# A light-work lane split in two, and the first attention's query and key copies dealt to three engines

### What is the reference?

```python
attn = softmax(einsum('bqhd,bkhd->bhqk', q, k) * scale)          # layers 0, 2, 3
aff  = where(cond_adj > 0, einsum('bnhd,bmhd->bnhm', qh, kh) / sqrt(dh), NEG) + label_bias
w    = softmax(aff); out = einsum('bnhf,hgf->bnhg', einsum('bnhm,bmf->bnhf', w, kv), Wout)   # layer 1, per d
```

### Which lines change?

1. **Two light lanes.** `SIDE`, the phases `edges` and `layer1`, now advances beside a main lane that holds all other light phases. The main lane is no longer a list: whenever a phase ends, the most urgent one that can start is taken (`urgency`, `next_light`), a norm together with the phase it feeds. `layer1` starts only while no MLP and no norm "0b" or "3b" is under way. The lanes have a PSUM bank each (`W_BANK_OF`).
2. **Steps moved.** `edges` begins 24 ticks into the first attention, the transpose of the maxima in layer 0 stands a step earlier, `STACK_TICKS` is 12, the projection is cut in three chunks of which the first comes two steps before the attention's end, and `v` of `qkv` stands three steps behind `qk`.
3. **Queries and keys of layer 0.** The 32 banks of `gv` are copied to f32 by DVE (even) and ACT (odd), and cast to bf16 by POOL.
4. **Layer 1's values.** The value operand keeps the 8 columns per head that are not zero: 32 columns instead of 128 for each of four row blocks, both directions summed in PSUM, so two results per batch (`y1`) instead of four.
5. The clearing of the stacked operands is done in two halves, each behind the heads that it overwrites, the values of layer 0 wait for `w0` alone, and `edges` for `wbias`.

The planner's steps, worked out from `schedule()`: the list had 446 steps and has 422. The step at which an attention's first scores stand:

| | (0,0) | (0,1) | (0,2) | (0,3) | (2,0) | (2,1) | (2,2) | (2,3) | (3,0) | (3,1) | (3,2) | (3,3) |
|---|---|---|---|---|---|---|---|---|---|---|---|---|
| before | 8 | 40 | 72 | 104 | 144 | 182 | 227 | 258 | 289 | 320 | 351 | 382 |
| now | 9 | 41 | 73 | 105 | 136 | 167 | 198 | 233 | 264 | 295 | 326 | 357 |

`edges` lay in steps 14 to 39 and lies in 32 to 63. `qkv` of (2,3) lies in steps 217 to 221, that of (3,0) in 242 to 246, of (3,2) in 302 to 306.

The diff, cut to its core:

```diff
-LIGHT = before(0, 0) + before(0, 1) + [("late mods",)] + [("edges", b) for b in range(B)]
-for _n, _a in enumerate(ATTENTIONS):
-    LIGHT += before(*ATTENTIONS[_n + ROOMS]) if _n + ROOMS < len(ATTENTIONS) else []
-    LIGHT += [("project", *_a)] + after(*_a)
-FM_TICK = 5
+LIGHT = sorted([("late mods",)] + [(name, b) for name in ("edges", "layer1") for b in range(B)]
...
+               + [("mlp", layer, b) for layer in (0, 3) for b in range(B)], key=urgency)
+FM_TICK = 6
+PROJECT_CHUNKS = {0: [(0, 3), (3, 6), (6, 8)], 2: [(0, 2), (2, 3), (3, 4)], 3: [(0, 2), (2, 3), (3, 4)]}
+PROJECT_EARLY = 2
-STACK_TICKS = 18
+STACK_TICKS = 12
...
+    def next_light():
+        latest = next(reversed([p for p in ticks if p in LIGHT and p not in SIDE]), None)
+        if latest and latest not in ended:
+            return latest
+        if latest and latest[0] == "norm" and latest[1] in FEEDS:
+            return (*FEEDS[latest[1]], latest[2])
+        return next((p for p in LIGHT if p not in ended and p not in SIDE and p[0] not in ("qkv", "mlp") and can_start(p)), None)
...
-            phase = next((p for p in LIGHT if p not in ended), None)
-            if phase and (phase in ticks or can_start(phase)) and (turn == 0 or phase in begun or phase not in ticks):
+            phase = next_light()
+            if phase and (turn == 0 or phase in begun or phase not in ticks):
+                tick(phase)
+            phase = next((p for p in SIDE if p not in ended), None)
+            if turn == 0 and phase and (phase in ticks or can_start(phase)):
                 tick(phase)
...
+SIDE_KEYS = ("nz", "sf", "q1", "kv1", "y1", "s1", "wT", "qw")
+W_BANK_OF = {key: int(key[0] in SIDE_KEYS or (key[0] == "ff" and key[2] == 1)) for key in WORK}
...
 # POOL, gv
+                    for n in range(H // 2):
+                        yield
+                        pool.wait_ge((g_by_dve, g_by_act)[n % 2], H // 4 * b + n // 2 + 1)
+                        nc.gpsimd.tensor_copy(qk0b[:, b % ROOMS, n], qk0[:, b % ROOMS, n]).then_inc(gb_ready, 1)
...
 # ACT, gv
-                        act.wait_ge(g_ready, H // 2 * b + n + 1)
-                        nc.scalar.copy(qk0b[:, b % ROOMS, n], qk0[:, b % ROOMS, n]).then_inc(gb_ready, 1)
+                        if n % 2:
+                            act.wait_ge(g_full, H // 2 * b + n + 1)
+                            nc.scalar.copy(qk0[:, b % ROOMS, n], s_bank("G", n, b).rearrange(
+                                "p (s t) -> p s t", s=2)).then_inc(g_by_act, 1)
...
 # PE, layer1
-                            for c in range(4):
-                                ins = nc.tensor.matmul(bank(key)[:, 0:128], vbd[:, d, c, :],
-                                                       wT[:, w % 2, c * 128:(c + 1) * 128],
-                                                       start=(c == 0), stop=(c == 3))
+                            for d in range(2):
+                                for c in range(4):
+                                    ins = nc.tensor.matmul(bank(key)[32 * c:32 * (c + 1), 0:128], vbd[:, d, c, :],
+                                                           wT[:, d, c * 128:(c + 1) * 128],
+                                                           start=(d == 0), stop=(d == 1))
```

More of the change, by code:

```diff
@@ L109, with urgency @@
-STACK_TICKS = 18
+FEEDS = {"0b": ("mlp", 0), "2a": ("qkv", 2), "3a": ("qkv", 3), "3b": ("mlp", 3)}
+NEEDS = {"0b": ("project", 0), "2a": ("layer1",), "2b": ("project", 2), "3a": ("norm", "2b"), "3b": ("project", 3)}
+def urgency(phase):
+    name, *args = phase
+    if name == "norm" and args[0] == "0a":
+        return 0 if args[1] < ROOMS else 4
+    if name in ("project", "norm") and args[0] != "3b":
+        return {"project": 1, "2b": 2, "2a": 3, "3a": 3, "0b": 5}[name if name == "project" else args[0]]
+    return {"edges": 6, "late mods": 7, "layer1": 5, "norm": 8, "qkv": 9, "mlp": 9}[name]
@@ L110 @@
+PROJECT_EARLY = 2
+TICKS = {"late mods": 2, "norm": FM_TICK + 2, "edges": 8, "gv": H // 2 + 2 * NT + 1, "attention": 2 * STEPS, "project": len(PROJECT_CHUNKS[0]) + 1,
+         "mlp": Y_TICK + 2, "layer1": L1_START + L1_TICKS, "qkv": 5}
+STACK_TICKS = 12
 EXTRA_EVERY = 4
@@ L120, in pt_slot, with mT_step_of @@
 def pt_slot(u):
-    return u % PT_RING if u < FIRST_LATE else (u - FIRST_LATE) % PT_LATE_RING
+    return u % PT_RING if u < FIRST_LATE else (u - FIRST_LATE + PT_RING) % PT_LATE_RING
 def pt_before(u):
     return next((v for v in range(u - 1, -1, -1) if pt_slot(v) == pt_slot(u)), None)
[L129 to L152, removed]
+SIDE = [("edges", b) for b in range(B)] + [("layer1", b) for b in range(B)]
+def mT_step_of(layer, group):
+    return GH * (group + 1) - (layer == 0)
 SCORE_TICKS = 2 * H - 1
+EDGE_TICKS = 24
 def schedule():
@@ L213, in walk @@
     for heavy, light in SCHEDULE:
-        for phase in light[:1] + heavy + light[1:] if light_first else heavy + light:
+        once = list(dict.fromkeys(light))
+        for phase in once + heavy + light[len(once):] if light_first else heavy + light:
             if phase not in going:
@@ L233, in turned_heads, with mT_step, x_before, x_after @@
     return [n, n + 1] if 0 <= n < H and n % 2 == 0 else []
-def mT_step(i):
-    return next((g for g in range(GROUPS) if mT_step_of(g) == i), None)
+def mT_step(layer, i):
+    return next((g for g in range(GROUPS) if mT_step_of(layer, g) == i), None)
 SCHEDULE = schedule()
+LIGHT_ORDER = list(dict.fromkeys(phase for _, light in SCHEDULE for phase in light))
+NORMS = [p for p in LIGHT_ORDER if p[0] == "norm"]
+NORMS_TO_H = [p for p in NORMS if p[1] != "2b"]
+ENDED_ORDER = list(dict.fromkeys(phase for _, light in SCHEDULE[::-1] for phase in light[::-1]))[::-1]
+X_UPDATES = [p for p in ENDED_ORDER if p[0] in ("project", "mlp", "layer1") or p[:2] == ("norm", "2b")]
+QKVS = [p for p in LIGHT_ORDER if p[0] == "qkv"]
+MLPS = [p for p in LIGHT_ORDER if p[0] == "mlp"]
+def x_before(phase):
+    earlier = [p for p in ENDED_ORDER[:ENDED_ORDER.index(phase)] if p in X_UPDATES and p[-1] == phase[-1]]
+    return X_UPDATES.index(earlier[-1]) + 1 if earlier else 0
+def x_after(*phase):
+    return X_UPDATES.index(phase) + 1
+def h_after(name, b):
+    return NORMS_TO_H.index(("norm", name, b)) + 1
 def s_plan():
@@ L844, in _ @@
                 nc.gpsimd.memset(wpad[3][:], 0.0).then_inc(pads_zero, 1)
-                walk(dict(attention=attention, norm=norm, layer1=layer1, qkv=qkv), light_first=True)
+                walk(dict(gv=gv, attention=attention, norm=norm, layer1=layer1, qkv=qkv), light_first=True)
             @block.scalar
@@ L892, in attention @@
                         yield
-                        g = mT_step(i)
+                        g = mT_step(layer, i)
                         if g is not None:
@@ L1536, in project @@
                          else wpad[layer])
-                    for c in range(chunks):
-                        ins = nc.tensor.matmul(bank(key)[:, 0:T], w[:, c, :], oT[:, b % ROOMS, c, :],
-                                               start=(c == 0), stop=(c == chunks - 1))
-                    done(ins, key)
-                    yield
+                    for first, last in PROJECT_CHUNKS[layer]:
+                        pe.wait_ge(o_done, O_BASE[layer, b] + last)
+                        for c in range(first, last):
+                            ins = nc.tensor.matmul(bank(key)[:, 0:T], w[:, c, :], oT[:, b % ROOMS, c, :],
+                                                   start=(c == 0), stop=(c == chunks - 1))
+                        if last == chunks:
+                            done(ins, key)
+                        yield
                 def mlp(layer, b):
@@ L1650, in qkv @@
                     done(ins, key)
+                    for _ in range(3):
+                        yield
                     key = ("v", layer, b)
```

306 lines of the change are left out of this document (172 added, 134 removed).

### What did one profiled run look like?

One profiled execution on the slowest core, in us unless ns is written; L12 is line 12 of the kernel. 1 busy time (PEld: TensorE's weight loads), 2 busy tenths in 40 slices (PEclk: granted clock), 3 DMA queues, 4 the chain that ended last, 5 costly groups with the idle time before them and its releaser, 6 DMA issues. The chain is left out here.

```text
span 549.1 us, 9302 instructions
## 1 busy us (share of the span) xinstructions
PE 434.4 (79%) x3196; PEld 283.1 (52%) x3196; DVE 316.5 (58%) x854; ACT 282.0 (51%) x597; POOL 177.9 (32%) x226
## 2 busy tenths in 40 slices
PE   2885888889898988888978868847887768877865
PEld 2552354556465555555566536424444556756643
DVE  2478774435754366543556585737767676575621
ACT  2322354374453645527444845623756655767653
POOL 2901221231623217562566252302222322231200
PEclk9988899999999999989988988976889998999996
DMA  8914200000000000013001300223030313040000
GB/s 248 219 9 46 31 1 1 1 1 1 0 1 2 2 0 1 2 34 82 1 1 35 82 0 2 63 69 96 20 87 27 99 33 91 1 106 30 2 11 10
DMA packets 33014, 21.24 MB, mean 39 GB/s; under 512 B 22472, under 2 KB 31048, under 8 KB 31432
## 3 DMA queue, kind: packets, MB, share of 16 engines
q1 hardware_dynamic: 32968, 20.65, 15.7%
HBM read 16.97 MB, written 3.67 MB: 38 GB/s over the span
## 5 line engine op out<-in xcount | busy, mean ns | idle before, releaser
L911 ACT ACTIVATE pt<-psum 128x512 f32<-128x512 f32 (+1 forms) x192 | 106.0, 556 | 91.0 <-PE psum L1450 40.5
L1080 DVE TENSOR_REDUCE negm<-psum 128x2 f32<-128x512 f32 x128 | 84.4, 685 | 36.6 <-PE psum L1398 19.0
L707 POOL TENSOR_TENSOR pairsum<-pt 128x256 f32<-128x256 f32 x64 | 46.7, 730 | 152.5 <-ACT pt L911 151.7
L718 POOL COPY big<-mT 32x1024 bf16<-32x1024 bf16 x32 | 33.4, 1043 | 115.0 <-ACT mT L903 114.5
L1426 PE MATMUL psum<-big 128*128 128x256 bf16 (+1 forms) x256 | 50.8, 268 | 12.0 <-POOL big L718 9.7
L1077 DVE TENSOR_REDUCE negm<-psum 128x3 f32<-128x384 f32 x64 | 35.2, 554 | 20.4 <-PE psum L1386 20.0
L1445 PE MATMUL psum<-big 64*128 64x256 f32 x256 | 40.5, 408 | 2.9 <-ACT pt L911 2.9
L1121 DVE TENSOR_TENSOR oT<-psum,rden 128x256 f32<-128x256 f32 x64 | 26.7, 418 | 26.8 <-ACT rden L927 23.9
L1349 PE MATMUL psum<-hT,pt 128*128 128x256 f32 x128 | 36.8, 422 | 1.6 <-DVE pt L1049 0.8
L1007 DVE SCALAR_TENSOR_TENSOR xT<-psum,mods_all,xb 128x256 f32<-128x256 f32 x20 | 9.7, 484 | 48.4 <-PE psum L1538 31.5
L1474 PE MATMUL psum<-pt,room 128*64 128x256 f32 x256 | 36.5, 408 | 0.0
(11 more groups left out here) (184 smaller groups left out, 902.4 us busy)
## 6 DMA issues: line engine op xcount, KB each, us to landing
big<-scratch SPq DMA_DIRECT2D x48, 192.0 KB
scratch<-room SPq DMA_DIRECT2D x48, 64.0 KB, 2.0
adj_s<-adj SPq DMA_DIRECT2D x16, 110.0 KB, 3.9
w0s<-w SPq DMA_DIRECT2D x1, 1536.0 KB, 9.8
w3s<-w SPq DMA_DIRECT2D x1, 1088.0 KB, 12.4
room<-wqk SPq DMA_DIRECT2D x2, 512.0 KB, 7.0
xT<-x_t SPq DMA_DIRECT2D x4, 128.0 KB, 7.2
w1s<-w SPq DMA_DIRECT2D x1, 512.0 KB, 10.2
```

Of the source, the lines that this page charges most:

```text
L707: nc.gpsimd.tensor_tensor(pairsum[:, u % SUM_RING, :], pt[:, pt_slot(u), 0:T], pt[:, pt_slot(u), T:2 * T], ALU.add).then_inc(pairsum_ready, 1)
L718: nc.gpsimd.tensor_copy(stacks[SHIFT_ROW:128, b % ROOMS, 0, GH * g:GH * (g + 1), :], mT[SHIFT_ROW:128, at % 2, :].unsqueeze(1).broadcast_t ...
L911: nc.scalar.activation(pt[:, pt_slot(u), 0:width], psum[:, ST_BANK + u % 2, 0:width], ACT.Exp, scale=EXP_SCALE[layer]).then_inc(pt_ready, 1)
L1080: ins = nc.vector.tensor_reduce(negm[:, g, 0:NT, j], bk.rearrange("p (q k) -> p q k", q=NT), AX_X, ALU.max, negate=True)
```

### What were the times without the change?

| | |
|---|---|
| runs | 548.39, 552.18, 552.02 us, median 552.02 us |
| the profiled execution's own time | 550.9 us |
| its span, first to last instruction | 549.1 us |
| mean granted clock of TensorE | 0.938 |
| PE matmul busy | 434.4 us (79%) |
| DVE, ACT, POOL busy | 316.5, 282.0, 177.9 us |

### What happened to the run time?

The edit saved 4.9% of the run time.

The changed kernel took **524.4 us** by the median of four runs (521.9 to 526.8), the kernel before 552.1 beside it: a ratio of 0.951, with a 95% interval of 0.945 to 0.957. Another set of runs gave 523.4 us and 0.948 (0.943 to 0.954). The forecast was 520. The profiled execution has a span of 522.1 us for 549.1.

What follows compares the result with a forecast made beforehand. PE bounds layer 0's attentions, a chain of scores, maxima, transpose and exponential layer 3's, with holes between some attentions. Terms -18 - 7 - 6 - 2 + 2 = -31 us give 520 us, range 498 to 543.

Steps and rivals of the forecast that it cites:

- start, with the casts: Up to the first exponential: -7 us from shorter POOL setup and later layer 1 masks; POOL's casts in layer 0: +2 us.
- layer 1's values: Layer 1's value matmuls with 32 instead of 128 columns: PE saves 8 to 13 us, -6 us on the path.
- holes: Exponential gaps ahead of (2,0), (2,1), (2,2): -43.3 us closed, +12 moved work, +13 waits for stacks, giving -18 us.
- end: Last projection: one of its four matmuls, not all four, stands behind the last `oT`, -2 us.
- I put that at 12 us from the first scores: At the start: time from the first scores, near 26.2 us, to the first exponential, near 38.5 instead of 45.78.
- The waits at (2,3), (3,0) and (3,2): PE waiting for the stacks' DMA before these attentions' scores: some 9, 4.5 and 3 us.
- the prediction's own last sign of being wrong: Three holes gone but the time in longer attentions, meaning half of 24.4 us was too little for the moved work.
- A granted clock near 1.0 from 270 to 380: Sign of being right: PE's clock near full speed there, where the holes had 0.86, 0.79 and 0.64.
- The casts: Layer 0's 32 casts on POOL, 0.66 us each: +2 us, between 0 and 12, from PE's waits and DVE operations lengthened.
- the side lane held PE up: Rival: PE waits on readers of `layer1`'s results in one bank, 73 us added, 593 us, or 556 with half; chance 0.08.
- the stacks bound three hand-overs: Rival: all seven hand-overs in layers 2 and 3 wait 5.61 us, 39 us instead of 13, time 546; chance 0.13.
- the steps removed as empty as that rival had them: Rival: 24 fewer steps worth 0.81 us or less each, moved work costs 24.4 us, no start gain: 539 or 546; chance 0.06.

Runs made afterwards that it cites:

- the experiment with repeated groups: Each of layer 1's eight groups of value matmuls issued four times with the same operands, against the changed kernel: 531.8 us, 0.964 of the kernel before, +8.5 us.

### Why was the prediction right, and which step failed?

The sum was -31 and the spans differ by -27.0. By its terms, set beside the stretches between first exponentials in which most of each was expected:

| term | forecast | measured | where |
|---|---|---|---|
| start, with the casts | -7 + 2 | +2.0 | up to (0,1) |
| layer 1's values | -6 | -6.4 | (0,1) to (0,3) |
| holes | -18 | -18.9 | (0,3) to (3,3): -15.3, +0.5, -4.1 |
| end | -2 | -3.7 | after the first exponential of (3,3); -2.6 after its last |

A stretch is not a term: work also moved from one stretch to another, and two of the four matches owe something to that, as shown below.

**The start is the step that failed**, and it is the whole error of 4 us and more. Right was that POOL's setup and one cast hold the first scores until near 26.2: they came at 25.78, released by POOL. Wrong was "I put that at 12 us from the first scores": it took 24.3. Even without the wait and at full clock it takes 19.9 (23.25 to 43.15), since PE's queue there alternates matmuls with eight waits for copies and maxima (5.5 us in all), although the masks are out of DVE's queue. Some 4 us are the clock's, which the sum had no term for: 2.7 of them behind PE's wait for POOL, 1.5 later and of open cause. The masks were a cost, but in (0,0) behind the first exponential.

**The holes** were right in sum, by luck in part, with a better eye for the DMA than for the place. The waits at (2,3), (3,0) and (3,2) were put at 9, 4.5 and 3 us and came as 8.9, 5.4 and 2.8. The stretch from (2,0) to (3,0) did not get shorter at all (137.7 to 138.2): the closed holes there came back as longer attentions and the wait at (2,3). From first to last exponential (2,1) went from 22.1 to 40.7 us and (2,2) from 22.2 to 32.4. That is the prediction's own last sign of being wrong, that the time has gone into longer attentions, and for two of the three holes it came true: half was too little there. A second batch of `layer1`, which before stood ahead of (2,0), lies in this stretch now. What was gained stood ahead of (2,0), 63.0 us from (0,3) for 47.7 now, and part of that is layer 1's narrower values. The hole of 9 us lies inside (2,2), not ahead of (2,3). "A granted clock near 1.0 from 270 to 380" is wrong: 0.86, where it was 0.88 before. Part of that stays open: from 330 to 338 us the clock was 0.50, and PE had no wait over 1.5 us near it.

**Layer 1's values**: a group takes 0.65 us, between the bounds of 0.54 and 1.07. PE saved 13.1 us (18.7 to 5.6). That the stretch from (0,1) to (0,3) got 6.4 us shorter does not confirm the -6. The value matmuls from 98 to 162 us before, and the first ones of the changed kernel, from 159 to 222 us:

```profile
L1617 PE MATMUL psum<-wT,room 128*128 128x128 f32 x32 | 4.4, 280 | 0.0
```
```profile
L1694 PE MATMUL psum<-wT,room 128*32 128x128 f32 x32 | 1.3, 279 | 0.0
```

From (0,1) to (0,2), where 4.8 of the 6.4 us were gained, no value matmul is left: those of the first batch have moved behind it. Only the other 1.6 us stand where narrow ones replace wide ones, and there a `qkv` came in. The better measure is the experiment with repeated groups. It says that 0.8 of such time is on the path where layer 1 now stands, and half was taken; 0.8 of 13.1 us would be some 11 us, an estimate. So this term was too small, and the holes, whose stretches hold the rest of it, gave less than the table says; the matching sums are partly luck.

**The casts**: 0.63 us for 0.66. Their cost was not where it was looked for: the first of them, behind POOL's setup, held the start. No short DVE operation on the maxima in layer 0 was stretched by a cast: 17 of them took 200 ns by the mean, and 199 with the casts on ACT. Behind the first pair PE waited 2.4 us in all for casts.

**The rivals**: no attention of layer 0 got longer, and PE waited 9.2 us in all for POOL's weights of `layer1`, 9.6 before, so the side lane held PE up no more than the list had; the stacks bound three hand-overs, not seven; and with the steps removed as empty as that rival had them the time would have been 539 or more. (Its 539 is 520 + 12 + 7; the sum written there does not give it.)

### What carries over to other kernels?

Price a wait of TensorE twice: what it waits, and the slower matmuls that may follow. Here 6.02 us of waiting were followed by 2.7 us of slower matmuls, and behind the 8.91 us at (2,3) the granted clock was 0.50 from 369.3 to 373.0 us. A stretch between two landmarks holds more than the term that one looks for: count in it the instructions that moved in and out before its length is called the gain of one change. Work on a queue that is not needed for the first result belongs behind that result, or into time in which that engine is idle anyway. When a transfer is late, planning its consumer later, so that other work goes first, can be faster than planning it early: six steps more took the wait at (3,0) away, while the one at (2,3), whose transfer came no earlier, only shrank.

### What did the runs show of the hardware?

DVE's two-input operation on the maxima, 0.168 us by the median, took 0.6 to 1.2 us four times in the changed kernel, each time beside a two-input operation of POOL. DVE's and POOL's rows at one of them:

```profile
404.53 1.17 DVE L1175 TENSOR_TENSOR m<-negm,m 128x8 bf16<-128x8 f32 x1
```
```profile
404.51 1.16 POOL L864 TENSOR_TENSOR room<-room 128x512 bf16<-128x512 f32 x1 [3.58 <-ACT room L1061]
```

It ends with POOL's operation, which began first. The Trainium skill, page "SBUF — State Buffer", section "Who interferes with whom", says that a DVE instruction with two SBUF inputs contends with one of GpSimd that reads SBUF. These rows agree. No cast on POOL met the operation on the maxima, but casts met another DVE operation with two inputs in SBUF, the product of the adjacency (L1254, 0.61 us by the median). DVE's and POOL's rows in the changed kernel, and then with `edges` early:

```profile
75.43 0.60 DVE L1254 TENSOR_TENSOR room<-adj_s,wbias 128x440 f32<-128x440 int32 x1
```
```profile
75.58 0.93 POOL L804 CAST room<-big 128x512 bf16<-128x512 f32 x1 [0.37 <-DVE big L1124]
```
```profile
38.56 0.79 DVE L1254 TENSOR_TENSOR room<-adj_s,wbias 128x440 f32<-128x440 int32 x1
```
```profile
38.27 0.61 POOL L804 CAST room<-big 128x512 bf16<-128x512 f32 x1
```

In each pair the one that began later took longer than usual: the cast 0.93 us instead of 0.61, the product 0.79 instead of 0.61. So a plain cast on POOL and a two-input operation of DVE hold each other up in either order.
